# Two attention and FFN layers over eight batches: which jobs compute layer B's projections

## The chip, the cores and the metric

The kernel runs on one core of a Trainium2 chip (trn2). The metric is the device time of one execution in microseconds, the median of several runs. The engines are called by their short names in the profile: PE is TensorE's matmuls, PEld its weight loads, DVE is VectorE, ACT is ScalarE, POOL is GpSimd, and SP is SyncE, which here only issues DMAs.

## The reference

The input is x of shape (8, 512, 128) in float32: 8 batches, 512 positions, width 128. Two layers follow, A and B, each of them an attention and an FFN, both with a layer norm in front and a residual behind:

```
x = x + attn_a(layernorm(x));  x = x + ffn(layernorm(x))
x = x + attn_b(layernorm(x));  x = x + ffn(layernorm(x))
```

attn_a has 16 heads of 8, biases, no scale and no mask. attn_b has the same heads, rotary positions on queries and keys, a scale of 8^-0.5 and a causal mask. The FFN has a hidden width of 384: silu(gate) times up, then the down projection, with int32 weights scaled by 1/127. Both layers use the same FFN weights. No batch depends on another.

## The kernel before

**Jobs.** A job is the attention of one layer over one batch: jobs 0 to 7 are layer A's batches 0 to 7, jobs 8 to 15 layer B's. A job has 16 quads (`QUADS`): four groups `g` of four heads, and in each group four blocks `kb` of 128 keys, so quad u is `g, kb = divmod(u, 4)`. In a quad TensorE computes transposed scores of four heads (`scores_t`, line 559, into `ps_t`), ScalarE takes their exp (`exp`, line 704), and TensorE weighs the values with the result of the quad before (`weigh_values`, line 578). In layer B the causal mask cuts the query columns to 512, 384, 256 and 128 in the four blocks of a group and adds two small masking matmuls to each score (lines 546 and 564). Beside that, the row maxima of the group two ahead are found: TensorE computes plain scores (`scores`, line 540), VectorE reduces them (`maxima`, line 851).

**A group's chain to the next.** The maxima of a group are split into bf16 parts on POOL (`split_maxima`), transposed on TensorE (`shift0` to `shift3`, line 466), copied by ScalarE (`copy_shift`) and sent by SP with two DMAs into rows of `qr` (`load_shift`, line 367). TensorE waits for them at the first quad of the group (`shift_loaded`). The shift of group g + 1 is transposed at quads 1, 5, 10 and 14.

**Steps between the quads.** Tables name the quad and the half of it after which TensorE does a step: `FRONT_A` (the projections of layer A two jobs ahead: norm, even and odd halves of queries and keys, values), `FRONT_B` (the same for layer B, at quads 6, 7 and 8), `TAIL` or `TAIL_B` (the output projection and FFN of the job before), `LATE_B` (in layer B from job 11 on the down projection of two jobs before, at quads 1, 2 and 3), `SHIFTS`. All steps use one PSUM bank, `ps_step`, one after the other: each waits until the step before has been read (`step_read`). In `TAIL`, used up to job 9, the middle norm's transposes are at (7, 1), the first gate product at (8, 1), the down projection at quads 14 and 15. In `TAIL_B`, used from job 10 on, the middle norm is at (9, 0), the first gate at (10, 1).

**The front of layer B** (`front_b`, batch `b_b`). VectorE takes the norm's statistics at quads 2 and 3. POOL applies them (`norm_1` at quad 3, `norm_2` at quad 4). TensorE transposes the result (`transpose_norm`, line 446, four transposes), ScalarE copies it (line 652), TensorE computes the even and the odd halves (`project_qk`, line 451), ScalarE copies each into `qk_raw` (line 673), and TensorE computes the values (`project_v`, line 457), copied by VectorE (line 819). POOL rotates (`rope_1` at quad 8, `rope_2` at quad 9), and three bf16 parts are split off: ScalarE at quad 11 (`high_part_b`, line 678), POOL (`rest_part_b`, line 1015), ScalarE at quad 13 (`mid_part`, line 667), POOL at quad 14 (`low_part`, line 994). SP then writes them to DRAM with nine DMAs (`store_parts`, lines 343 and 346), from where the job that uses them loads its rows of queries and keys group by group (`load_rows`, line 360, three groups ahead).

**SP's queue.** SP issues in program order. In each group of a job: the rows of the group three ahead (four DMAs), the finished `o` of the group before (`move_o`: one DMA of sums, line 373, and four of columns, line 381), the shift of the next group (two DMAs, line 367), then, in the first group, the reciprocals (lines 386 and 389). The nine stores of layer B's parts stand at the end of the fourth group, those of layer A's parts at the end of the second. Finished outputs are stored at the end of the second group in jobs from 11 on, and at the end of job 9.

**The loops.** `turns` writes jobs out one by one, but for `LOOP_A` and `LOOP_B`, whose jobs are turns of a loop on every engine. The methods of `Turn` decide on `job0`, the first job of the loop, what a body holds.

Of the kernel before, what the change touches and what calls it, by code (L numbers as in the profile page):

```python
# [32 lines left out]
NB, T, D, H = 8, 512, 128, 16  # L33
# [40 lines left out]
class Turn:  # L74
# [3 lines left out]
    def __init__(self, layer, t, t0):  # L78
        self.layer, self.t, self.t0 = layer, t, t0
        self.job, self.job0 = layer * NB + t, layer * NB + t0  # L80
        self.front_a = layer == LA and t0 + 2 < NB
        self.tail = self.job0 > 0
        self.front_b = 2 <= self.job0 < NB + 2
        self.b_a = t + 2
        self.b_b = self.job - 2
        self.late = self.job0 > NB + 2
        prev = self.job - 1
        self.tail_layer = LA if self.job0 <= NB else LB
        self.tail_b = prev - self.tail_layer * NB
        steps = dict(SHIFTS)  # L90
        if self.job0 == JOBS - 1:
            del steps[(14, 0)]
        if self.front_a:
            steps.update(FRONT_A)
        if self.job0 == JOBS - 1:
            steps.update(TAIL_IN_LAST)
        elif self.tail:
            steps.update(TAIL if self.job0 < NB + 2 else TAIL_B)
        if self.late:
            steps.update(LATE_B)  # L100
        if self.front_b:
            steps.update(FRONT_B)
        self.steps = steps
        whole = [name for _, name in sorted(steps.items()) if "part" not in name]
        self.order = {name: i for i, name in enumerate(whole)}
# [38 lines left out]
CASTS = 5  # L144
TWO_ONES = float(np.array([0x3F803F80], np.uint32).view(np.float32)[0])
LOOP_A = (2, 6)
LOOP_B = (3, 7)


def turns(eng, body):  # L150

    for layer, (lo, hi) in ((LA, LOOP_A), (LB, LOOP_B)):
        for t in range(lo):
# [1011 lines left out]
```

## Time and profile before

| | us |
|---|---|
| median of 3 runs | 944.27 |
| lowest and highest | 943.86, 947.06 |
| the profiled execution's own time | 945.45 |
| its span, first to last instruction | 943.4 |
| TensorE, VectorE, ScalarE, POOL busy in the span | 836.2, 667.3, 600.0, 277.2 |
| mean granted TensorE clock | 0.951 |

The span is what the trace shows; what lies around it, 2.0 us, is the start and the end of the execution. A job was cut off at its first matmul of line 559. The page is an average over all jobs; a view by windows shows each by itself.

### The profile page before, as it was taken

To read this page: it belongs to the slowest core of one execution; us is meant where nothing else is said; L and a number is where in the kernel's file an instruction comes from. 1 tells how busy PE (TensorE), PEld (TensorE's weight loads), DVE (VectorE), ACT (ScalarE), POOL (GpSimd) and SP (SyncE) were. 2 spreads that over 40 slices of the span, in tenths; PEclk is the share of its full clock that TensorE was granted. 3 is DMA by queue.
4 is the path that set the end of the run, shared out by engine and by line. 5 is a ranking of instruction groups with operands and counts; after the bars stand their busy time and mean duration, and the time that the engine had idled before them with its cause. 6 is when DMAs were issued, how large, how long until landed. Compare 5 with 4: busy or idle time off the path is not lost.

```text
span 943.4 us, 21591 instructions
## 1 busy us (share of the span) xinstructions
PE 836.2 (89%) x7232; PEld 347.5 (37%) x7232; DVE 667.3 (71%) x1024; ACT 600.0 (64%) x1290; POOL 277.2 (29%) x371
## 2 busy tenths in 40 slices
PE   2588899999999999899898988979999999999875
PEld 1221223323233332223244444534545454545333
DVE  4688888888888898878875665647676767666313
ACT  1157777787777788768785655646566656565531
POOL 2321231544446345162352515301111111111100
PEclk9579999999999999999998997979999999999797
DMA  5824141335444244423215142241211111111010
GB/s 134 217 51 109 45 101 41 70 75 118 98 98 107 56 98 104 93 52 75 70 39 119 39 95 52 56 102 42 55 55 52 52 52 52 52 52 38 19 31 12
DMA packets 66590, 67.81 MB, mean 72 GB/s; under 512 B 17377, under 2 KB 49121, under 8 KB 66529
## 3 DMA queue, kind: packets, MB, share of 16 engines
q1 hardware_dynamic: 66528, 67.02, 29.7%
q8 instruction: 36, 0.59, 0.3%
q14 instruction: 26, 0.20, 0.1%
HBM read 33.69 MB, written 27.79 MB: 65 GB/s over the span
## 4 chain that ended last, share of the span: by engine, by line
PE 72%; issue 8%; ACT 7%; DVE 5%; SPq 4%; DMA 2%; POOL 1%; ACTq 0%; DVEq 0%; POOLq 0%
PE ps_o L578 20%; PE ps_t L559 15%; PE ps_step L479 9%; PE ps_s L540 7%; PE ps_step L486 5%; ACT probs L704 4%; PE ps_step L451 3%; DVE shift_words L851 3%; PE ps_s L546 2%; PE ps_t L564 2%; PE ps_step L446 2%; PE ps_step L473 2%; SPq L381 2%; PE ps_step L457 2%; SPq L360 1%
## 5 line engine op out<-in xcount | busy, mean ns | idle before, releaser
L851 DVE TENSOR_REDUCE shift_words<-ps_s 128x2 f32<-128x1024 f32 (+3 forms) x512 | 513.2, 1021 | 137.1 <-PE ps_s L546 94.3
L704 ACT ACTIVATE probs<-ps_t 128x512 f32<-128x512 f32 (+3 forms) x1024 | 484.8, 520 | 183.5 <-PE ps_t L564 104.0
L559 PE MATMUL ps_t<-qr,kr 51*128 51x512 bf16 (+3 forms) x1024 | 278.1, 353 | 47.3 <-ACT probs L704 36.0
L540 PE MATMUL ps_s<-kr,qr 48*128 48x512 bf16 (+3 forms) x1024 | 251.2, 354 | 14.8 <-DVE shift_words L851 11.4
L578 PE MATMUL ps_o<-probs,vaug 128*32 128x512 f32 (+3 forms) x2048 | 239.6, 541 | 0.5 <-ACT probs L704 0.5
L559 PEld LDWEIGHTS ps_t<-qr,kr 51*128 51x128 bf16 x1024 | 72.6, 93 | 302.7 <-ACT probs L704 247.0
L1022 POOL TENSOR_TENSOR shift_words<-shift_words 128x16 f32<-128x16 f32 x64 | 13.9, 217 | 281.5 <-DVE shift_words L851 281.5
L564 PE MATMUL ps_t<-halves_b 64*128 64x64 bf16 (+1 forms) x1024 | 87.1, 207 | 0.0
L546 PE MATMUL ps_s<-halves_b 64*128 64x128 bf16 (+1 forms) x1024 | 83.6, 206 | 0.0
L564 PEld LDWEIGHTS ps_t<-halves_b 64*128 64x128 bf16 x1024 | 66.6, 98 | 17.0 <-issue 3.9
L540 PEld LDWEIGHTS ps_s<-kr,qr 48*128 48x128 bf16 x1024 | 59.7, 94 | 26.5 <-DVE shift_words L851 20.7
L546 PEld LDWEIGHTS ps_s<-halves_b 64*128 64x128 bf16 x1024 | 64.0, 97 | 13.6 <-issue 2.3
L833 DVE SCALAR_TENSOR_TENSOR gate_act<-tanh_g,ps_step 128x512 f32<-128x512 f32 x45 | 31.0, 688 | 47.3 <-ACT tanh_g L687 47.3
L578 PEld LDWEIGHTS ps_o<-probs,vaug 128*32 128x32 f32 x2048 | 40.7, 109 | 53.2 <-issue 41.6
L486 PE MATMUL ps_step<-wd,hidden 128*128 128x128 f32 x384 | 54.8, 288 | 2.2 <-DVE hidden L838 2.2
L479 PE MATMUL ps_step<-normed_t_mid,wg 128*128 128x512 f32 x90 | 51.6, 656 | 2.2 <-DVE v_all L819 2.1
L486 PEld LDWEIGHTS ps_step<-wd,hidden 128*128 128x128 f32 x384 | 46.4, 192 | 16.5 <-issue 9.2
L479 PE MATMUL ps_step<-normed_t_mid,wu 128*128 128x512 f32 x90 | 51.0, 648 | 1.4 <-DVE gate_act L833 1.4
L961 POOL TENSOR_TENSOR rstd_mid<-var_eps_mid,minus_half 128x4 f32<-128x4 f32 x16 | 16.1, 1009 | 122.7 <-DVE var_eps_mid L791 122.7
L683 ACT COPY shift_rows<-ps_step 48x128 bf16<-48x128 bf16 x64 | 16.6, 260 | 51.9 <-PE ps_step L466 51.7
L838 DVE TENSOR_TENSOR hidden<-ps_step,gate_act 128x512 f32<-128x512 f32 x45 | 31.0, 688 | 17.2 <-PE ps_step L479 16.2
L824 DVE TENSOR_TENSOR x_all<-ps_step,x_all 128x512 f32<-128x512 f32 (+1 forms) x32 | 22.1, 691 | 21.9 <-PE ps_step L486 17.3
(107 smaller groups left out, 697.0 us busy)
## 6 DMA issues: line engine op xcount, KB each, us to landing
parts_a<-qk_parts_A SPq DMA_DIRECT2D x56, 128.0 KB, 2.5
parts_b<-qk_parts_B SPq DMA_DIRECT2D x56, 128.0 KB, 2.5
qr<-parts_a SPq DMA_DIRECT2D x64, 96.0 KB, 2.7
kr<-parts_a SPq DMA_DIRECT2D x64, 96.0 KB, 2.7
qr<-parts_b SPq DMA_DIRECT2D x64, 96.0 KB, 2.5
kr<-parts_b SPq DMA_DIRECT2D x64, 96.0 KB, 2.5
o_cols<-o_raw SPq DMA_DIRECT2D x256, 16.0 KB
recip_cols<-recip SPq DMA_DIRECT2D x16, 256.0 KB, 3.6
```

The costliest lines, as they stand in the source:

```text
L451: nc.tensor.matmul(bank, wqkv[kind][:, e, :], normed_t[kind][:, :], start=True, stop=True).then_inc(step_written, 1)
L479: nc.tensor.matmul(bank, w[:, 128 * hb:128 * hb + 128], normed_t["mid"][:, :], start=True, stop=True).then_inc(step_written, 1)
L486: mm = nc.tensor.matmul(ps_step[:, 128 * i:128 * i + 128], hidden[:, hb, 128 * i:128 * i + 128], wd[:, 128 * hb:128 * hb + 128], start=hb ...
L540: mm = nc.tensor.matmul(bank[:, r, 0:keys], qr[part, g, pair, 128 * qt:128 * qt + 128], kr[part, g, pair, 0:keys], start=True, stop=layer ...
L546: mm = nc.tensor.matmul(bank[:, r, keys - 128 + first:keys], halves_b[part, EYE, half, :], halves_b[part, MASK_S, half, first:128], start= ...
L559: mm = nc.tensor.matmul(bank[:, q0:T], kr[part, g, pair, 128 * kb:128 * kb + 128], qr[part, g, pair, q0:T], start=True, stop=layer == LA)
L564: mm = nc.tensor.matmul(bank[:, q0:q0 + last], halves_b[part, EYE, half, :], halves_b[part, MASK_T, half, 0:last], start=False, stop=half ...
L578: mm = nc.tensor.matmul(ps_o[OROW * n:OROW * n + OROW, q0:T], vaug[:, g, kb, n, :], probs[:, kb % 2, j, q0:T], start=kb == 0, stop=kb == T ...
L704: nc.scalar.activation(probs[:, kb % 2, j, q0:T], ps_t[j % 2][:, q0:T], ACT.Exp, scale=1.0 if layer == LA else float(DH) ** -0.5).then_inc ...
L833: nc.vector.scalar_tensor_tensor(out=gate_act[:, :], in0=tanh_g[:, :], scalar=1.0, in1=bank, op0=ALU.add, op1=ALU.mult).then_inc(step_read, 1)
L838: nc.vector.tensor_tensor(hidden[:, hb, :], bank, gate_act[:, :], ALU.mult).then_inc(step_read, 1)
L851: nc.vector.tensor_reduce(shift_words[:, g % 2, first:first + stride + 1:stride], ps_s[pair][:, :, 0:keys], AX.X, ALU.max, negate=True).th ...
```

## The change

`front_b` was true for jobs 2 to 9 and `b_b` was the job's number less 2. It is now true for jobs 6 to 13, and `b_b` is the job's number less 6. So layer B's projections of batch b are made in job b + 6 where they were made in job b + 2, and are used in job b + 8. Six of the eight such jobs are now in layer B (8 to 13) and two in layer A (6 and 7); before it was two (8 and 9) and six (2 to 7). The loop of layer B ends one turn earlier, so that job 14, which has no front, is written out. No instruction is added to or taken from a front, and the tables of steps are the same.

```diff
@@ -80,9 +80,9 @@
         self.job, self.job0 = layer * NB + t, layer * NB + t0
         self.front_a = layer == LA and t0 + 2 < NB
         self.tail = self.job0 > 0
-        self.front_b = 2 <= self.job0 < NB + 2
+        self.front_b = NB - 2 <= self.job0 < 2 * NB - 2
         self.b_a = t + 2
-        self.b_b = self.job - 2
+        self.b_b = self.job - (NB - 2)
         self.late = self.job0 > NB + 2
@@ -144,7 +144,7 @@
 LOOP_A = (2, 6)
-LOOP_B = (3, 7)
+LOOP_B = (3, 6)
```

The windows below have these columns: start and end in us, length, then for PE, PEld, DVE, ACT and POOL the busy time and the number of instructions, the granted clock, the share of the DMA engines and GB/s. The windows of quads are, in this order: quads 6 to 8 of job 9, the same of job 12, quads 4 and 5 of job 8, of job 9 and of job 12, quads 0 to 3 of job 12, quads 3 and 4 of job 6 and of job 7, quads 14 and 15 of job 9 and of job 12. A group by line has busy time and mean ns of one, then the idle time before. A line of a timeline has its start, how long it took, engine, line, operation, and how many were merged; in brackets stands the engine's idle time just before it and what ended it.

## Rows read from the trace of the kernel before

**Rows 1.** The page, section 4: the chain that ended last, by engine.
```profile
PE 72%; issue 8%; ACT 7%; DVE 5%; SPq 4%; DMA 2%; POOL 1%; ACTq 0%; DVEq 0%; POOLq 0%
```

**Rows 2.** Windows of jobs 1, 2-5, 6, 7, 9, 10, 11-13.
```profile
103.21:158.23 55.02, 51.45 (x324) 16.20 (x325) 47.45 (x64) 42.12 (x81) 13.65 (x22) 1.00 0.30 71
158.23:386.39 228.16, 219.26 (x1362) 72.96 (x1362) 197.06 (x300) 179.19 (x340) 110.83 (x121) 1.00 0.39 89
386.39:444.24 57.85, 53.15 (x325) 16.11 (x326) 46.26 (x62) 42.68 (x81) 21.30 (x26) 0.97 0.30 69
444.24:499.32 55.08, 51.35 (x390) 19.49 (x389) 40.48 (x62) 42.56 (x81) 21.75 (x27) 1.00 0.30 70
553.98:611.41 57.43, 51.77 (x582) 26.39 (x581) 34.69 (x62) 32.82 (x81) 21.36 (x25) 0.91 0.29 68
611.41:664.87 53.46, 46.18 (x541) 22.48 (x541) 32.07 (x50) 29.88 (x76) 6.93 (x16) 0.90 0.29 70
664.87:808.56 143.69, 135.72 (x1693) 71.91 (x1693) 98.81 (x153) 88.75 (x228) 21.27 (x49) 1.00 0.19 52
```

**Rows 3.** Groups of PE instructions by line, in job 9.
```profile
L451 PE MATMUL ps_step<-normed_t_B,wqkv_b 128*128 128x512 f32 x4 | 2.3, 645 | 0.2 <-ACT normed_t_B L652 0.2
L457 PE MATMUL ps_step<-wqkv_b,normed_t_B 128*128 128x128 f32 x8 | 1.2, 288 | 0.0
L446 PE MATMUL ps_step<-identf,normed_B 128*128 128x128 f32 x4 | 0.7, 287 | 0.0
```

**Rows 4.** Windows of some quads, in the order told above.
```profile
577.95:589.06 11.11, 10.61 (x120) 5.49 (x119) 7.07 (x18) 6.65 (x17) 7.37 (x7) 1.00 0.13 39
731.73:738.18 6.45, 6.12 (x98) 3.42 (x97) 5.23 (x16) 4.05 (x12) 3.23 (x4) 1.00 0.32 91
511.61:520.52 8.91, 8.59 (x73) 4.30 (x73) 4.37 (x4) 4.67 (x10) 3.61 (x6) 0.62 0.32 83
568.00:577.95 9.95, 9.59 (x73) 4.66 (x74) 4.37 (x4) 4.66 (x10) 3.08 (x6) 0.54 0.30 73
724.96:731.73 6.77, 6.18 (x75) 3.49 (x74) 5.06 (x5) 4.67 (x10) 1.50 (x2) 1.00 0.29 69
712.77:724.96 12.19, 11.52 (x155) 7.22 (x154) 7.76 (x10) 6.88 (x18) 0.86 (x4) 1.00 0.22 62
395.40:403.96 8.56, 6.53 (x32) 1.11 (x33) 6.01 (x12) 4.46 (x9) 3.42 (x5) 0.80 0.24 63
453.26:459.04 5.78, 4.63 (x32) 1.03 (x32) 5.64 (x12) 4.33 (x9) 2.64 (x5) 1.00 0.21 65
604.81:611.41 6.60, 6.60 (x91) 4.80 (x90) 2.85 (x6) 2.96 (x10) 2.56 (x3) 1.00 0.29 61
755.11:760.66 5.55, 5.55 (x70) 2.60 (x70) 3.34 (x7) 2.91 (x10) 0.29 (x2) 1.00 0.03 5
```

**Rows 5.** Timeline of SP about the ends of jobs 8 and 9.
```profile
550.81 5.08 SPq L343 DMA_DIRECT2D parts_b<-qk_parts_B  x6
...
608.23 3.98 SPq L343 DMA_DIRECT2D parts_b<-qk_parts_B  x6
612.25 2.81 SPq L346 DMA_DIRECT2D parts_b<-qk_parts_B  x3
615.11 1.26 SPq L393 DMA_DIRECT2D out_x<-x_all  x1
```

**Rows 6.** Timeline of PE: a wait each in jobs 1, 6, 8, 9, 10.
```profile
130.67 0.63 PE L446 MATMUL ps_step<-identf,normed_mid 128*128 128x128 f32 x4 [1.66 <-POOL normed_mid L974]
...
399.76 0.60 PE L559 MATMUL ps_t<-qr,kr 51*128 51x512 bf16 x1 [1.42 <-DMA qr<-shift_rows]
...
511.61 0.40 PE L559 MATMUL ps_t<-qr,kr 51*128 51x512 bf16 x2 [1.47 <-DMA qr<-shift_rows]
...
568.00 0.62 PE L559 MATMUL ps_t<-qr,kr 51*128 51x512 bf16 x2 [2.38 <-DMA qr<-shift_rows]
...
625.94 0.62 PE L559 MATMUL ps_t<-qr,kr 51*128 51x512 bf16 x2 [2.74 <-DMA qr<-shift_rows]
```

## The prediction

> **What bounds the kernel now.** I read the page first: the chain that ended last is 72% TensorE, with 7% ScalarE, 5% VectorE and 4% the queue of SP [rows 1]. The averages hide that the 16 jobs differ, so next I cut the span at the first transposed-score matmul of each job and asked for each engine's busy time by window [rows 2]. The reader is to see three kinds of job. Job 1 (layer A, no B projections) takes 55.02 us. Jobs 2 to 5 (layer A with B projections) take 228.16 us, 57.04 each. Jobs 11 to 13 (layer B, no B projections) take 143.69 us, 47.90 each, with TensorE busy 135.72 of them. Job 9 (layer B with B projections) takes 57.43 us at a granted clock of 0.91. Job 10, which has no projections, still takes 53.46 us at 0.90. So a job pays for the projections of the job before it; the third view, the timelines of the DMA queue and of TensorE about the turn of a job, says how (below).
>
> **What the change moves.** `front_b` goes from jobs 2 to 9 to jobs 6 to 13. Jobs 2 to 5 lose the B front, jobs 10 to 13 gain it, jobs 6 to 9 keep it for other batches. Jobs 0, 1, 7, 8, 9 and 15 keep their instructions and I leave their times. The trace of before holds a job of nearly every new kind, so I price whole jobs.
>
> *Layer A, jobs 2 to 5.* Each becomes what job 1 is now: front of A, tail, no B. 228.16 - 4 x 55.02 = 8.1 us saved [rows 2]. The four transposes, two 512-column products of two passes and four value products of a front are 0.7 + 2.3 + 1.2 = 4.2 us of TensorE in a job [rows 3], 16.8 for four; half of it is given back, because in job 1 TensorE stands 1.66 us before the transposes of the middle norm, waiting for POOL's normed_mid [rows 6], a latency that the B front covers today. Those four waits are what is late next. Job 1's clock stayed at 1.00 with that wait. Should it drop after one of them, the price is about that of job 6's drop, 8.56 - 5.78 = 2.8 us less its longer wait, so near 1.5 each. I take none; two of them go into the upper rival.
>
> *Job 6.* It keeps its front, but job 5 no longer stores B parts. Today job 6 waits 1.42 us for the shift rows at its second group, and runs part of the next quads at half clock [rows 6]; its quads 3 and 4 take 8.56 us against 5.78 in job 7 [rows 4]. Whole jobs: 57.85 against 55.08 [rows 2]. I take 3.0 saved (2.8 to 3.4). Layer A in sum: -11.1.
>
> *Layer B, the work itself, jobs 10 to 13.* It comes at quads 6, 7 and 8. Job 12 takes 6.45 us there, job 9 11.11 us, with the B front and also the middle norm's transposes and the first gate product, which jobs from 10 on do elsewhere [rows 4]. Those two are about 0.6 and 1.1 us by the like forms [rows 3]. That gives 11.11 - 1.7 = 9.4, so +3.0 us a job. From above, nothing hides: 4.2. From below, all of TensorE's idle time of such a job, (143.69 - 135.72) / 3 = 2.7 us, takes it in: 1.5 [rows 2, 3]. I take 3.0, as it is from the same quads with the same work: 12.0 for four. ScalarE's four copies and casts, VectorE's statistics and value copy, and POOL's rotation lie beside TensorE: layer B has ScalarE busy 32.82 of 57.43 us and VectorE 34.69 even in job 9 [rows 2].
>
> *Layer B, the nine stores.* `store_parts` stands in SP's queue after the third group, ahead of the next job's row loads, `o` moves and its first shift load. In job 9 to 10 the nine issues take from 608.23 to 615.06, one output store 1.3 more, and behind them SP issues without a pause; TensorE starts group 1 of job 10 at 625.94, after 2.74 us of waiting for the shift rows [rows 5, 6]. From the first store to that start: 17.71, less the output store's 1.3 (jobs 11 on store later) 16.4; job 8 to 9 gives 568.00 - 550.81 = 17.2. The stores start 3.42 us after quad 14 begins. Quads 14 and 15 take 6.60 us in job 9 and 5.55 in jobs like 12 [rows 4], so the stores start 2.1 us ahead of the next job, and its group 1 can start 14.3 to 15.1 us into it. Without a wait it starts at 12.19 (job 12, which has the late down projection there as cover) [rows 4]. The stall is 2.1 to 2.9; I take 2.4 at the start of jobs 11, 12, 13 and 14: 9.6. Job 10 has its stall today. Nothing below zero, since the queue issues in order; zero if the issues were quicker.
>
> The Trainium skill, DMA: Bandwidth & Descriptors, section "Issuing engines are not separate DMA queues", says that what a sequencer spends on starting DMAs is usually small beside the DMA. By that rule nine issues would hold back nobody, and the sum would be without the stall and the clock term below, near 946. The rows speak against it here: six issues took 3.98 us and three 2.81 [rows 5].
>
> *Layer B, the clock.* After the shift wait quads 4 and 5 take 9.95 us at a granted clock of 0.54 in job 9 and 8.91 at 0.62 in job 8, whose only wait was 1.47 us; unslowed they take 6.77 in job 12 [rows 4, 6]. So +2.1 or +3.2 each time that the clock goes to its lower level, 1.2 GHz. In the changed jobs the wait is split by the late down projection, and job 1 shows that 1.66 us can pass without a drop. Bounds 0 and 3.2; I take 2.0, near job 8: 8.0 for four.
>
> Sum: 12.0 + 9.6 + 8.0 - 11.1 = +18.5 us. Writing job 14 out, where it was a turn of the loop, I put at 0: in jobs 11 to 13, the loop's, no idle time of TensorE is left beyond the 2.7 us that are used above as a bound [rows 2].
>
> The profiled execution took 945.45 us (span 943.4 and 2.0 around it), 1.2 above the median of 944.27. 945.45 + 18.5 = 964.0, on the median's scale 962.8: I say **963 us**.
>
> **Rivals.**
> 1. *Stall, no clock drop.* The pieces of the late down projection break the wait up. For it: job 1's 1.66 us. Against: 1.42 and 1.47 us were each followed by a drop [rows 6]. 18.5 - 8.0 = +10.5: 955.
> 2. *Everything at its upper end.* 4 x (3.6 + 2.9 + 3.2) - 11.1 + 3 for two drops in layer A = +30.7: 975. For it: job 9 pays all of this in one job.
> 3. *SP keeps up.* No stall and no drop: 12.0 - 11.1 = +0.9, 945, no change. For it: the late down projection gives SP 1 to 2 us more than it has in job 10. Against: 14.3 is still after 12.19.
> 4. *The other side: the B front falls into layer B's idle TensorE time.* Layer A is held by three engines in turn (TensorE 219.26, VectorE 197.06, ScalarE 179.19 of 228.16 us), layer B by TensorE and small waits for exps [rows 2], so a front could cost less in B than it costs in A: 4 x 1.5 - 11.1 = -5.1 without stalls, 939. It decides if quads 6 to 8 of job 11 stay under 8 us and group 1 starts within 12.5 us. Against: job 9's 11.11 us.
>
> **How the numbers follow.** Forecast 0.62 (957 to 972), rival 1 0.13, rival 2 0.12, rival 3 0.07, rival 4 0.05; 0.01 for what I don't see. The range 953 to 975 leaves out rivals 3 and 4 and half of rival 2. A change under 0.5%, 4.7 us, can't be told from none here. Faster by more: 0.05 (rival 4). Within: 0.07 (rival 3). Slower by more: 0.88.
>
> **What would show it.** Jobs 2 to 5 at 55 us each with a wait for normed_mid; job 6 at about 55. Jobs 11 to 13 at 55 us each, quads 6 to 8 of them at 9.5 us, a wait of TensorE for the shift rows before group 1, SP issuing without a pause over the turn of the job, and the clock at half for 3 to 10 us behind it. Job 14 with the stall, though it has no B front of its own. I am wrong if group 1 of jobs 11 to 14 starts 12.2 us into the job, if the clock holds at 1.00 there, or if jobs 2 to 5 don't fall below 56.

## The result, and the profile after

The changed kernel takes 969.78 us in the median of 4 runs (966.72 to 971.63), the kernel before 945.66 (943.86 to 950.58). The ratio is 1.0243 with a 95% interval of 1.0192 to 1.0295: slower, as forecast, and inside the range of 953 to 975, but 6.8 us above the 963 that was named. The profiled execution took 966.72 us (span 964.9, clock 0.945), against 945.45: +21.3 where the sum said +18.5.

The page of the kernel after, section 4, the chain that ended last by engine:

```profile
PE 63%; issue 10%; SPq 10%; DVE 6%; ACT 6%; DMA 3%; POOL 2%; DVEq 0%; POOLq 0%; ACTq 0%
```

It answers to [rows 1]. TensorE's share fell from 72% to 63%, and the queue of SP rose from 4% to 10%. Nothing in the page's busy times tells that: TensorE is busy 838.7 us against 836.2. So the jobs have to be looked at one by one again.

Windows of the kernel after: jobs 1, 2 to 5, 6, 7, 9, 10, 11 to 13, 14. The columns are those of [rows 2]: start and end, length, busy PE, PEld, DVE, ACT, POOL, clock, DMA share and GB/s.

```profile
104.54:159.56 55.02, 51.45 (x326) 16.19 (x326) 47.42 (x64) 42.11 (x81) 13.63 (x22) 1.00 0.29 71
159.56:381.46 221.90, 207.07 (x1297) 65.19 (x1297) 190.03 (x256) 167.11 (x320) 54.10 (x85) 0.99 0.28 69
381.46:436.52 55.06, 51.36 (x326) 16.06 (x326) 46.04 (x62) 42.54 (x81) 21.27 (x26) 1.00 0.17 45
436.52:492.76 56.24, 51.72 (x389) 19.48 (x389) 40.57 (x62) 42.66 (x81) 21.70 (x27) 1.00 0.29 69
548.28:606.14 57.86, 51.73 (x581) 26.37 (x580) 34.68 (x62) 32.81 (x81) 21.34 (x25) 0.91 0.27 67
606.14:663.29 57.15, 49.31 (x558) 24.10 (x557) 33.98 (x61) 33.00 (x81) 21.11 (x25) 0.91 0.28 68
663.29:826.91 163.62, 146.83 (x1742) 77.29 (x1741) 103.98 (x186) 98.17 (x243) 64.07 (x76) 0.99 0.31 75
826.91:881.67 54.76, 48.97 (x566) 25.23 (x565) 32.75 (x51) 29.65 (x76) 7.05 (x17) 0.91 0.31 75
```

Against [rows 2]: jobs 2 to 5 gave back 6.3 us (228.16 to 221.90), job 6 gave 2.8 (57.85 to 55.06). Job 10 took 3.7 more, jobs 11 to 13 19.9 more (143.69 to 163.62), and job 14, which has no front in either kernel, 5.3 more (from 49.42 in its window of 808.56 to 857.98). The rest is small: job 7 +1.2, job 8 +0.9, job 9 +0.4, job 0 +1.6 and job 15 with the end -2.2, the last two with their granted clock (0.93 to 0.88, and 0.85 to 0.87).

Where the 6.9 us of a job like 12 went is seen in its quads. Windows of the kernel after: quads 6 to 8 of job 12, quads 0 to 3 and 4 to 5 of the same job, quads 4 and 5 of job 14.

```profile
739.49:749.60 10.11, 9.11 (x113) 5.01 (x113) 6.19 (x18) 5.42 (x15) 6.38 (x7) 1.00 0.25 71
717.26:732.72 15.46, 11.77 (x155) 7.27 (x154) 9.47 (x21) 6.87 (x18) 2.44 (x5) 1.00 0.60 129
732.72:739.49 6.77, 6.18 (x74) 3.51 (x74) 4.37 (x4) 4.66 (x10) 2.92 (x6) 1.00 0.35 100
842.94:852.73 9.79, 9.43 (x74) 4.50 (x74) 4.89 (x5) 4.66 (x10) 1.50 (x2) 0.55 0.30 76
```

Against [rows 4], quads 6 to 8 take 10.11 us where they took 6.45: that is the front itself, +3.7. Quads 0 to 3 take 15.46 us where they took 12.19, +3.3, with TensorE busy hardly longer (11.77 against 11.52): that is waiting. Quads 4 and 5 are the same 6.77 at full clock; in job 14 they run at 0.55 and take 9.79.

The wait itself, in the timelines of SP, VectorE and TensorE of the kernel after about the start of job 13 (772.09); the columns are start, length, engine, line, operation, and in brackets the idle time before and what ended it.

```profile
770.27 4.76 SPq L343 DMA_DIRECT2D parts_b<-qk_parts_B  x6
775.22 2.81 SPq L346 DMA_DIRECT2D parts_b<-qk_parts_B  x3
778.71 0.62 SPq L360 DMA_DIRECT2D qr<-parts_b  x1
...
781.03 0.67 SPq L373 DMA_DIRECT2D sums<-o_raw  x1
781.75 2.74 SPq L381 DMA_DIRECT2D o_cols<-o_raw  x4
784.64 1.54 SPq L367 DMA_DIRECT2D qr<-shift_rows  x2
...
783.51 0.55 DVE L843 RECIPROCAL recips<-sums 128x64 f32<-128x64 f32 x1 [2.71 <-DMA sums<-o_raw]
...
784.67 0.23 PE L540 MATMUL ps_s<-kr,qr 48*128 48x128 bf16 x2 [2.00 <-DVE shift_words L851]
787.53 0.40 PE L559 MATMUL ps_t<-qr,kr 51*128 51x512 bf16 x2 [1.01 <-DMA qr<-shift_rows]
```

SP issues nine stores, then everything that was queued behind them, with hardly a pause from 770.27 to 786.18. The stores themselves were ready: POOL ended the low parts at 769.33, while the queue was still at the shift before (its last issue ended at 770.00). Two things wait for the queue, not one: VectorE's reciprocals wait 2.71 us for the sums, the row maxima stand behind them in VectorE's order, and TensorE waits 2.00 us for those; only the last 1.01 us is the wait for the shift rows.

### The profile page after: what moved, and what is told of

Same layout as the page of the kernel before. It is cut to its first block, busy times and chain, and to the rows that moved or that the text cites. A ratio compares the mean times of both kernels' runs of the same rounds, so it can differ in the third digit from the quotient of the medians.

```text
span 964.9 us, 21271 instructions
## 1 busy us (share of the span) xinstructions
PE 838.7 (87%) x7232; PEld 346.3 (36%) x7232; DVE 667.1 (69%) x1024; ACT 600.5 (62%) x1290; POOL 277.2 (29%) x371
## 4 chain that ended last, share of the span: by engine, by line
PE 63%; issue 10%; SPq 10%; DVE 6%; ACT 6%; DMA 3%; POOL 2%; DVEq 0%; POOLq 0%; ACTq 0%
PE ps_o L578 18%; PE ps_t L559 13%; PE ps_step L479 9%; PE ps_s L540 6%; PE ps_step L486 3%; PE ps_step L451 3%; ACT probs L704 3%; DVE shift_words L851 3%; SPq L343 2%; SPq L381 2%; PE ps_step L446 2%; SPq L360 2%; PE ps_s L546 2%; PE ps_step L473 2%; DMA qr<-shift_rows 2%
## 5 line engine op out<-in xcount | busy, mean ns | idle before, releaser
L486 PEld LDWEIGHTS ps_step<-wd,hidden 128*128 128x128 f32 x384 | 46.8, 193 | 17.2 <-issue 9.3
L683 ACT COPY shift_rows<-ps_step 48x128 bf16<-48x128 bf16 x64 | 16.5, 258 | 53.0 <-PE ps_step L466 53.0
L838 DVE TENSOR_TENSOR hidden<-ps_step,gate_act 128x512 f32<-128x512 f32 x45 | 30.9, 686 | 17.3 <-PE ps_step L479 16.2
L695 ACT COPY o_raw<-ps_o 128x512 f32<-128x512 f32 x64 | 37.1, 580 | 0.5 <-PE ps_o L578 0.5
```

Source lines behind the costliest of these rows:

```text
L486: mm = nc.tensor.matmul(ps_step[:, 128 * i:128 * i + 128], hidden[:, hb, 128 * i:128 * i + 128], wd[:, 128 * hb:128 * hb + 128], start=hb ...
L695: nc.scalar.copy(o_raw[:, g % 2, :], ps_o[:, :]).then_inc(o_copied, 1)
L838: nc.vector.tensor_tensor(hidden[:, hb, :], bank, gate_act[:, :], ALU.mult).then_inc(step_read, 1)
```

## The experiments

**Without the stores.** Is it the stores that make the turn of a job slow? The nine stores are made for batch 0 only, and every layer B job loads batch 0's rows. The waits for the stores that are not made go with them.

```diff
-                    if g == 3 and turn.front_b:
+                    if g == 3 and turn.front_b and turn.job0 == NB - 2:
                         store_parts(LB, turn.b_b)
...
-                        src = parts_dram[layer][b, side]...
+                        src = parts_dram[layer][b if layer == LA else 0, side]...
```

> The changed kernel, in which only batch 0's nine stores of layer B's parts are made (in job 6); all layer B jobs load batch 0's rows, so that part of the output is another. Everything else is issued as in the changed kernel. Theory 1 (the stores hold back the shift rows and the sums in the DMA queue, and the waits bring the clock down): jobs 8 to 14 lose their waits at the turn of the job (2.2, 3.6, 3.7, 0.7, 3.3, 3.3, 3.8 us by the changed kernel's trace) and the slow quads behind them (11.6 us), so 966.7 - 32 = about 935; quads 0 to 3 of job 12 take 12.2 us and quads 6 to 8 still 10.1. Rival (only the projections' matmuls cost in layer B, the waits have another cause): 960 to 967, quads 0 to 3 of job 12 stay at 15.5.

It took 935.97 us (one execution). Windows of quads 0 to 3 and 6 to 8 of job 12 in this kernel:

```profile
698.40:710.59 12.19, 11.52 (x154) 7.22 (x154) 8.85 (x20) 6.87 (x18) 1.81 (x4) 1.00 0.16 43
717.36:727.48 10.12, 9.12 (x114) 5.03 (x113) 6.21 (x18) 5.42 (x15) 6.39 (x7) 1.00 0.22 68
```

Quads 0 to 3 are back at 12.19 us to the hundredth, and quads 6 to 8 stay at 10.12. So the two costs are apart: 3.7 us a job are the front's work, and the waiting at the turn of a job, with the slow quads behind it, is the stores': in jobs 8 to 14 no wait for sums or shift rows is left. (Job 7, behind the one group of stores that is still made, waits 1.12 us for its shift rows, and a drop of the clock in quad 1 of job 11 came here too, without a stall.) The stores with all that follows them weigh 966.72 - 935.97 = 30.8 us of the changed kernel, but not all of that is the change's, as the kernel before has stores at the end of jobs 7 to 9 too. Jobs 11 to 14 have them by the change alone: they take 204.11 us here and 218.38 in the changed kernel, 14.3 more. With the front's 3.7 us in three of them, 11.0, that makes the 25.3 us by which these four jobs grew (193.11 to 218.38).

**Small stores.** Is it the issuing or the bytes? As the kernel without stores (SP's wait for the low parts is back), but seven batches issue their nine DMAs with 32 of 512 columns.

```diff
-            def store_parts(layer, b):
+            def store_parts(layer, b, small=False):
...
+                cols = slice(0, 32 if small else T)
-                    sp.dma_start(q[:, 2 * n:2 * n + 2, :], qk_parts[kind][0:64, part, :, :])...
+                    sp.dma_start(q[:, 2 * n:2 * n + 2, cols], qk_parts[kind][0:64, part, :, cols])...
```

> As the kernel with batch 0's stores alone, but the other seven batches issue their nine stores too, each with 32 of its 512 columns (a sixteenth of the bytes). Theory 1a (what costs is the time in which the queue issues nine DMAs): as the changed kernel, 963 to 971, nine issues still 6 to 8 us, quads 0 to 3 of job 12 about 15.5 us. Theory 1b (what costs is the bytes, the transfers behind them land late): like the kernel without stores, 935 to 940, quads 0 to 3 of job 12 at 12.2 to 13.

It took 952.49 us (one execution), between the two, so neither half of the question was right alone. Window of quads 0 to 3 of job 12, and SP's timeline about that job's start (706.27):

```profile
706.27:720.42 14.15, 11.77 (x155) 7.26 (x154) 9.47 (x21) 6.87 (x18) 2.37 (x4) 1.00 0.19 43
...
704.47 4.75 SPq L344 DMA_DIRECT2D parts_b<-qk_parts_B  x6
709.41 2.20 SPq L347 DMA_DIRECT2D parts_b<-qk_parts_B  x3
712.15 0.35 SPq L362 DMA_DIRECT2D qr<-parts_b  x1
```

With a sixteenth of the bytes 1.96 of the 3.27 us of waiting are still there. The six issues take 4.75 us, as with all bytes (4.76); the three behind them take 2.20 where they took 2.81, and the row load behind those 0.35 where it took 0.62. All that the three lost is in the last of them, the smallest (`K_PARTS`: three parts, two, one); the two ahead of it take 0.61 each in both kernels. That last issue in the changed kernel, and then in this one:

```profile
776.82 1.21 SPq L346 DMA_DIRECT2D parts_b<-qk_parts_B  x1
...
711.00 0.61 SPq L347 DMA_DIRECT2D parts_b<-qk_parts_B  x1
```

So in job 12 the larger part of the price is the queue's time to issue nine DMAs. The bytes add to it, and not by the size of the DMA that is being issued; that they do so through what is still under way ahead of it is my reading, and no run shows it by itself. Over the whole kernel the two weigh nearly the same: 952.49 - 935.97 = 16.5 us for the issues and 966.72 - 952.49 = 14.2 us for the bytes, each with its drops of the clock.

**The loop alone.** The kernel before with `LOOP_B = (3, 6)`, nothing else.

> The kernel before with the loop of layer B one turn shorter and job 14 written out, and nothing else. Theory 1: no change, ratio 0.995 to 1.005, jobs 11 to 14 at 47.9 us each but for clock drops. Rival (a longer program, a written-out job or the instruction fetch is part of the 21 us): 2 to 6 us slower, in job 14 or at its turn.

The ratio is 0.9997 (0.9961 to 1.0033, 10 runs). Jobs 11 to 13 take 143.62 us where they took 143.69. Writing job 14 out costs nothing.

**Half the change.** Layer B's front in jobs 4 to 11.

```diff
-        self.front_b = 2 <= self.job0 < NB + 2
+        self.front_b = 4 <= self.job0 < 12
...
-        self.b_b = self.job - 2
+        self.b_b = self.job - 4
...
-LOOP_A = (2, 6)
-LOOP_B = (3, 7)
+LOOP_A = (2, 4)
+LOOP_B = (4, 7)
```

> Half the change: layer B's front in jobs 4 to 11, four jobs ahead of its use. Theory 1 prices jobs one by one: jobs 2 and 3 save 2.0 us each, jobs 10 and 11 get the front (+3.7 each), jobs 11 and 12 the wait at their turn (+0.7 to 3.3 each), the clock 0 to 6: +4 to +16, about 955, ratio 1.01. Rival (the cost comes from the chain of six such jobs in a row, a backlog that grows): under +4 us.

The ratio is 1.0062 (1.0028 to 1.0096), 953.65 us against 948.30, +5.4. Windows of this kernel: jobs 10, 11 and 12.

```profile
607.97:665.49 57.52, 49.32 (x557) 24.12 (x557) 33.99 (x61) 33.00 (x81) 21.10 (x24) 0.91 0.29 69
665.49:720.26 54.77, 49.91 (x581) 25.83 (x580) 34.68 (x62) 32.78 (x81) 21.32 (x26) 0.97 0.32 76
720.26:770.77 50.51, 46.77 (x565) 24.13 (x565) 32.88 (x51) 29.58 (x76) 7.15 (x17) 0.97 0.33 79
```

Job 10 takes 57.52 us against 57.15 in the changed kernel, and job 12, here without a front but behind a job with one, 50.51 against 47.89 in a quiet one (a drop of the clock in it is part of that, granted 0.97). The price goes by jobs; no backlog builds up over six of them.

**The middle norm half a quad later.** Why did a front taken out of layer A give back only 2 of its 4.2 us? In the changed kernel the transposes of the middle norm go from (7, 1) to (8, 0) in jobs 1 to 5.

```diff
             steps.update(TAIL if self.job0 < NB + 2 else TAIL_B)
+            if self.job0 < NB - 2:
+                del steps[(7, 1)]
+                steps[(8, 0)] = "norm_mid"
```

> The changed kernel with the middle norm's transposes of jobs 1 to 5 at (8, 0) where they stood at (7, 1). Theory 1 (a front taken out of layer A gives back only half of its 4.2 us because TensorE then waits 1.62 us for POOL's normed_mid): the wait goes, jobs 2 to 5 take 53.4 to 53.9 us where they took 55.1, five jobs save 6 to 8 us in sum, 959 to 961. Rival (VectorE or ScalarE hold a layer A job at 55 us whatever TensorE waits for): the idle time turns up at another line and jobs 2 to 5 stay at 54.8 to 55.2.

It took 960.85 us (one execution), within what was expected, but not for that reason alone. Before, in the changed kernel's job 2, and a window of job 3 in this one:

```profile
187.06 0.63 PE L446 MATMUL ps_step<-identf,normed_mid 128*128 128x128 f32 x4 [1.62 <-POOL normed_mid L974]
```

```profile
213.70:268.07 54.37, 51.76 (x325) 16.36 (x324) 47.38 (x64) 41.75 (x80) 13.55 (x22) 1.00 0.29 70
```

The wait for normed_mid is gone from the trace, and job 3 takes 54.37 us where it took 55.18: 0.8 saved, half of the 1.6, and 4.1 over the five jobs where 6 to 8 were expected. A wait for exps of 0.35 us stands before quad 8 instead. So the wait for POOL is a part of the answer, and not the larger one. Job 3 took 57.07 us before and 55.18 in the changed kernel; of its front's 4.2 us 2.3 were not given back, and the later norm brings 0.8 of them. TensorE's waits for exps grow in that job from 0.9 us before to 1.4 in the changed kernel and 1.8 in this one, which is another 0.9: waits that its work had covered. The rest is open. Of the remaining 1.8 us against the changed kernel 1.4 are the drop of the clock that its job 4 had.

**The stores in another place, all eight.** The kernel before with layer B's stores in the next job's queue, six behind the reciprocals of the first group and three at the end of the second.

```diff
-                    if g == 3 and turn.front_b:
-                        store_parts(LB, turn.b_b)
+                    if g < 2 and 3 <= turn.job0 < NB + 3:
+                        store_parts(LB, turn.b_b - 1, (g,))
...
-LOOP_A = (2, 6)
+LOOP_A = (3, 6)
```

> The kernel before with layer B's stores taken from the end of their own job and put into the next job's queue: the six of the queries behind the reciprocals of its first group, the three of the keys at the end of its second group; the loop of layer A starts one turn later for it. Theory 1 (at the turn of a job the queue has no room for nine issues, in the middle of a group it has): the waits and slow quads in jobs 6, 8, 9 and 10 go, 2.8 + 3.3 + 6.3 + 7.2 us by the traces, about 926, ratio 0.98. Rival (the nine issues cost the same wherever they stand): the waits come back before quad 8 or at the output projection, 940 or more.

The ratio is 1.0008 (0.9984 to 1.0031): no gain, and the rival's number. Its mechanism shows once in layer B, where job 10 waits 1.84 us for shift rows ahead of quad 8. Even so jobs 8, 9 and 10 fell to 52.4, 52.0 and 50.0 us. Jobs 3 to 5 rose to 63.1, 61.5 and 61.5. The timelines of SP and TensorE in job 4 of this kernel:

```profile
302.15 4.76 SPq L344 DMA_DIRECT2D parts_a<-qk_parts_A  x6
307.09 2.82 SPq L347 DMA_DIRECT2D parts_a<-qk_parts_A  x3
310.10 3.81 SPq L347 DMA_DIRECT2D parts_b<-qk_parts_B  x3
314.18 1.08 SPq L361 DMA_DIRECT2D qr<-parts_a  x1
...
320.70 1.54 SPq L368 DMA_DIRECT2D qr<-shift_rows  x2
...
323.58 0.38 PE L560 MATMUL ps_t<-qr,kr 51*128 51x512 bf16 x1 [2.90 <-DMA qr<-shift_rows]
```

The second group of those jobs already holds layer A's nine stores. Three more make twelve in a row, and the shift of group 3 is late by 2.90 us.

**The stores behind the reciprocals in the changed kernel.** All nine in the first group of the next job, layer B's jobs written out.

```diff
-LOOP_B = (3, 6)
+LOOP_B = (3, 3)
...
-                    if g == 3 and turn.front_b:
-                        store_parts(LB, turn.b_b)
+                    if g == 0 and NB - 1 <= turn.job0 < 2 * NB - 1:
+                        store_parts(LB, turn.t + 1 if turn.layer == LB else 0)
```

> The changed kernel with all nine stores behind the reciprocals in the first group of the next job, and layer B's jobs all written out instead of a loop. Here the rows of group 0 are loaded right behind them and wait until they have landed. Theory 1: quads 0 to 3 of jobs 11 to 14 take 12.2 us, and the wait comes back ahead of group 2 (quad 8), 3 to 5 us a job, as the queue reaches the next shift about 29 us into the job where it is wanted at 25.6: 963 to 975 in all. Rival (the stores are harmless once they are behind the sums and the shift): 935 to 945.

It took 1001.3 us (one execution), far above the expected 963 to 975. Quads 0 to 3 are at 12.1 us in jobs 12 to 14, as expected, and the wait is ahead of quad 8, as expected, but it is 3.5 to 6.4 us where 3 to 5 were expected, and it is there from job 7 on. Timelines of SP and TensorE in job 13:

```profile
811.81 3.89 SPq L344 DMA_DIRECT2D parts_b<-qk_parts_B  x6
815.75 2.80 SPq L347 DMA_DIRECT2D parts_b<-qk_parts_B  x3
822.40 0.32 SPq L361 DMA_DIRECT2D qr<-parts_b  x1
...
827.64 1.53 SPq L368 DMA_DIRECT2D qr<-shift_rows  x2
...
830.42 0.61 PE L560 MATMUL ps_t<-qr,kr 51*128 51x512 bf16 x2 [6.10 <-DMA qr<-shift_rows]
```

From 818.55, the end of the last issue, to 822.40 the queue stands: the rows of group 0 of the next job are read from what was just stored, so SP waits 3.9 us for the landing of the last of them, and all that is queued waits with it. (The page of this kernel's profile gives 2.8 us as the median from a store's issue to its landing.) Slow quads come on top: the granted clock of job 11, with a wait of 5.58 us, is 0.84, that of job 13, with 6.10, is 0.94. The changed kernel wants the first rows a quarter of a job after such a store, and that leaves this place no room.

**The stores where there is room.** The kernel before with the stores of jobs 2 to 4 left alone, and those of jobs 5 to 9 in the next job, three in the first group and six in the second.

```diff
-                    if g == 3 and turn.front_b:
+                    if g == 3 and turn.front_b and turn.job0 < 5:
                         store_parts(LB, turn.b_b)
+                    if g < 2 and 6 <= turn.job0 < NB + 3:
+                        store_parts(LB, turn.b_b - 1, (g,))
...
-LOOP_A = (2, 6)
+LOOP_A = (2, 5)
```

> The kernel before with the stores of jobs 2 to 4 left where they are, and those of jobs 5 to 9 made in the next job: three in its first group behind the reciprocals, six at the end of its second. Theory 1 (room in the queue is what counts: in jobs 3 to 5 the second group also holds layer A's nine stores and has none, in jobs 6 to 10 it has): jobs 6, 8, 9 and 10 take about 55.1, 51.4, 51.3 and 46.4 us where they took 57.9, 54.7, 57.4 and 53.5, jobs 2 to 5 stay at 57.0; 926 to 930, ratio 0.980 to 0.985. Rival (any place costs what it saves, as in the version that moved all eight): 940 or more, with a new wait for shift rows ahead of quad 8 or 12 in jobs 6 to 10.

It took 930.06 us, ratio 0.9856 (0.9785 to 0.9927). Jobs 6, 8, 9 and 10 took 55.1, 52.3, 52.0 and 49.1 us: the waits at their first group are gone; in job 10 one of 1.19 us for the shift of group 3 was left. The ratio is just above the 0.980 to 0.985 that was expected, as jobs 8, 9 and 10 took 0.9, 0.7 and 2.7 us more than they should have. The theory of room holds in the main: the median is 10 us under the rival's 940, and the rival's sign, a new wait, shows in one job of five.

**The same, and the middle norm half a quad later in jobs 1 and 15.**

```diff
-TAIL_IN_LAST = {(5, 1): "out_proj", (7, 1): "norm_mid", ...
+TAIL_IN_LAST = {(5, 1): "out_proj", (8, 0): "norm_mid", ...
...
+            if self.job0 == 1:
+                del steps[(7, 1)]
+                steps[(8, 0)] = "norm_mid"
```

> As the one before, and the middle norm's transposes half a quad later, at (8, 0), in job 1 and in job 15, the two jobs without a front of layer B that wait for POOL's normed_mid there. Theory 1: job 1 saves 0.8 us as in the changed kernel with this move; job 15 shortens its wait of 2.39 us to under 1.5 and may keep its clock: 1 to 4 us under the kernel without it, 923 to 929. Rival (the tail of the last job is a chain through gate and up that only starts later): no gain in job 15.

It took 922.21 us (918.79 to 927.16), ratio 0.9772 (0.9725 to 0.9818), against 944.99 for the kernel before on the same chip. It is faster than both kernels of this case. Windows of this kernel: jobs 6, 8, 9, 10 and job 15 to the end, and the wait that is left in job 15.

```profile
386.28:441.34 55.06, 51.36 (x325) 16.07 (x325) 46.17 (x62) 42.53 (x81) 21.23 (x25) 1.00 0.29 70
496.39:548.52 52.13, 48.44 (x581) 25.19 (x580) 34.65 (x62) 32.81 (x81) 21.33 (x25) 1.00 0.30 75
548.52:599.32 50.80, 48.19 (x582) 25.40 (x581) 34.65 (x62) 32.81 (x81) 21.34 (x25) 1.00 0.30 74
599.32:645.59 46.27, 42.55 (x541) 21.45 (x541) 32.21 (x50) 29.87 (x76) 6.93 (x16) 1.00 0.36 89
837.19:917.00 79.81, 59.83 (x548) 32.72 (x547) 30.92 (x61) 32.47 (x80) 6.58 (x11) 0.91 0.10 28
...
862.30 0.63 PE L452 MATMUL ps_step<-identf,normed_mid 128*128 128x128 f32 x4 [1.18 <-POOL normed_mid L980]
```

Jobs 9 and 10 took 57.43 and 53.46 us in [rows 2]; here they take 50.80 and 46.27. The end from job 15 on takes 79.81 us against 83.8 in the kernel without the later norm; the wait for normed_mid fell from 2.39 to 1.18 us, and the clock, which fell behind the longer wait, held in those quads. That is 4 us for a wait shortened by 1.2. The two kernels' intervals overlap, so the 8 us between them are not shown to be the norm's alone.

## Why the prediction was right or wrong, point by point

**Direction and range: right.** The fronts cost more in layer B than they free in layer A, and the stores stop the jobs behind them, job 14 too.

**Jobs 2 to 5, forecast -8.1, measured -6.3.** The structure was right: each is a copy of job 1, 55.1 us, with a wait of 1.62 us for normed_mid where job 1 had 1.66. Most of the difference is one drop of the clock in job 4 (56.5 us), the mishap that I had priced at 1.5 us and left out of the sum.

**Job 6, forecast -3.0, measured -2.8.** Right.

**The front's work, forecast +3.0 a job, measured +3.7: mis-sized.** I took job 9's quads and subtracted the norm's transposes and the gate product by their own durations. But in job 9 these two had stood where TensorE would wait for exps, and in job 12 of the kernel after two such waits are seen, at the start of quad 8 and of quad 9 (its timeline):

```profile
746.11 0.56 PE L559 MATMUL ps_t<-qr,kr 51*128 51x512 bf16 x2 [0.46 <-ACT probs L704]
749.60 0.33 PE L559 MATMUL ps_t<-qr,kr 51*128 51x384 bf16 x1 [0.37 <-ACT probs L704]
```

They are 0.8 us together. In quads 6 to 8 of job 9 TensorE waits for no exp at all, and in the kernel before job 12's own have 0.3. Step removed, cover removed: the same thing that I had seen for layer A in job 1 and did not apply to layer B. It makes 2.7 us over four jobs. (The upper rival's 3.6 for this term has no source in the prediction, whose bound from above was 4.2.) The kernel without stores has the same 10.12 us, so nothing of it is the stores'.

**The stall, forecast 2.4 each in jobs 11 to 14, 9.6 in all; measured 0.4, 3.3, 3.3 and 3.8, 10.8 in all: mis-sized.** The place, the start (2.1 us ahead of the job, measured 1.8) and the chain were right. The chain took 17.3 us from the first store to TensorE's start (770.27 to 787.53), and I had bounded it by 16.4 and 17.2. Both bounds of the chain came from jobs that are written out. Jobs 11 to 13 are turns of a loop, and there six stores took 4.76 us where they took 3.98 in job 9 to 10 [rows 5] (the written-out version above shows 3.89). In job 13 they took 5.62, as one of the six issues took 1.47 us, and job 14 waited longest. Job 11 lost only 0.4 us by waiting: the stores ahead of it, at the end of job 10, are written out and took 3.98, and a drop of the clock in its quad 1 had given the queue 1.6 us. And of the two waiters I named one: the larger part stands at VectorE's reciprocals.

**The clock, forecast +8.0, measured +3.1: the step that failed.** I gave every stall a drop like job 8's. Of the four, one came: +3.0 in job 14. To it come a drop of 1.6 in quad 1 of job 11 and the end of one of 1.5 that job 14 had in its quad 1 in the trace of before. Jobs 12 and 13 waited 2.00 and 1.01 us and kept the upper level, 2.4 GHz; job 14, with 2.98 us in one piece, lost 3.0 us (9.79 against 6.77, granted 0.55). Its wait in the timeline of TensorE:

```profile
840.39 0.23 PE L540 MATMUL ps_s<-kr,qr 48*128 48x128 bf16 x2 [2.98 <-DVE shift_words L851]
```

In the kernel with small stores job 13 fell as well, though its waits were shorter. And the wait for normed_mid in job 1, 1.65 or 1.66 us, stands in nine of the traces; in four of them the clock fell behind it, and job 1 took 56.5 to 56.6 us where it took 55.0. So the length of the wait does not decide it alone, and the same wait goes either way. The Trainium skill, TensorE: Matmul & The Clock Gate, section "Part 1: The HAM clock gate", calls the number of matmuls that run at the low clock at a kernel's start run-variable; the traces show the like of the fall, with quad 5 of job 13 at a granted 1.00 in the changed kernel and 0.53 in the one with small stores. The term should have had a chance in it: one stall in four brought the clock down here. Why that one, no run shows.

**What the sum had no term for.** Jobs 7 to 9 took 2.4 us more, though their instructions are the same. For jobs 7 and 8 the queue shows where: in the kernel before the six stores ahead of each took 3.98 us, in the changed kernel they took 5.12 and 4.75, mostly as one of the six issues took 1.4 to 1.5 us where the others take 0.6 to 0.7. The timeline of SP of the kernel after, at the end of job 6:

```profile
432.60 5.12 SPq L343 DMA_DIRECT2D parts_b<-qk_parts_B  x6
```

These 1.1 and 0.8 us are the 1.2 and 0.9 that jobs 7 and 8 took more. Job 7's wait for its shift rows was 0.68 and 0.70 us in the two kernels with the fronts where they were (the kernel before and the one with the loop alone), and 1.12 to 1.59 in the changed kernel and the three of the experiments that keep its fronts and its stores of job 6. So it goes with the change; why one issue takes so long stays open. So the sum was near in part by luck, for terms that were off with both signs: layer A 2.0 too much gain, the fronts 2.7 too little, the stalls 1.2 too little, the clock 4.9 too much, jobs 7 to 9 2.4 missing, jobs 0 and 15 with the end -0.6. The median of four runs lies 3.1 above the profiled one, which adds to the distance from 963.

**The rivals.** The prediction weighed a rule of the Trainium skill, DMA: Bandwidth & Descriptors, section "Issuing engines are not separate DMA queues": what a sequencer spends on starting a DMA is usually small beside the DMA itself. It does not carry over to nine of them in a row. One issue takes about 0.61 us, where the profile of the changed kernel gives 2.5 as the median from a store's issue to its landing, but nine hold the queue for 7.8 us, and with a sixteenth of the bytes still for 7.1. The stalls of 3.3 to 3.8 us behind them rule out the third rival, a queue that keeps up. The first, a stall without a drop of the clock behind it, came in jobs 11, 12 and 13, but dearer fronts, the drop in job 14 and jobs 7 to 9 carried the time past its 955. The second, everything at its upper end, had the front's work and the stall nearly right (3.7 and 3.3 to 3.8 against 3.6 and 2.9) and the clock wrong. The other side, a front that falls into layer B's idle time, was ruled out by quads 6 to 8, 10.1 us where it needed under 8.

## What to carry to other kernels

A queue that issues DMAs in order is an engine with busy time of its own: add up its issues between the last instant at which an urgent one may go and the first at which it can, and put bulk stores where the next urgent one is far away. Moving work out of a stage takes its cover away from other waits, moving it in adds it at full price where nothing waits, so the saving and the cost of one piece of work are not the same number. Price the clock's drop by a chance, as a wait that brings it down in one run does not in the next.

## What the runs showed of the hardware

- Six DMA issues of the same form took 3.9 to 4.0 us where the job was written out (3.98 in job 9 of the kernel before, 3.89 in the kernel with layer B written out) and 4.76 where it was the turn of a loop. A single issue took about 0.61 us in both; what differs lies between the issues.
- Some groups took longer by one issue: 5.08 [rows 5], 5.12 and 4.75 written out and 5.62 in the loop, where one of the six took 1.4 to 1.7 us.
- The issue time of the three stores at the end of the row fell from 2.81 to 2.20 us with a sixteenth of the bytes, all of it in the last and smallest (1.21 to 0.61); that of the six ahead of them stayed at 4.75.
- Waits of 2.00 and 1.01 us close together left the clock at its upper level in two jobs of one run, while single waits of 1.42 and 1.47 us [rows 6] were followed by the lower one. So was a wait of 0.56 us for exps in job 14 of the kernel before (3.4 us at the lower level), while the same wait in job 12 was not.
